# A graph-attention block on 8 cores: the graph layer is rewritten to one four-bank score group and four shared work banks

## The chip, the cores and the metric

The kernel runs on all 8 cores of one Trainium2 chip. Each core works on 16 of the 128 graphs and none talks to another. The time of a run is the device time of its slowest core, in microseconds. The profile shows one execution on one core (core 2 unless another is named); its clock starts with the span.

## What is computed

Each graph has 128 nodes with 256 features. Three attention layers (4 heads of 64) with a mask come first, each with a residual and a layer norm. The fourth layer is the graph layer, and it is the one that changes:

```
m    = x @ map_w.T + map_b                       # 8 heads of 32 features
n    = m / max(|m| per head, 1e-8);  cos = n @ n.T, zero where masked
q, k = m @ q_w.T + q_b,  m @ k_w.T + k_b
p    = softmax(q @ k.T / sqrt(32), masked) * keep
adj  = (cos > 0.1) * p
out  = relu((adj @ (x @ gcn_map_w.T + gcn_map_b)) @ gcn_W.T / (adj.sum(-1) + 1))
x    = layernorm(x + out)
```

The kernel folds the map weights into the query and key weights, and gcn_W into the value weights, ahead of this layer.

## The kernel before

A core's 16 graphs are 8 units of two graphs (GB = 2); unit u belongs to stream u % 2. Every engine has its program written out by hand, and semaphores tie them together. There is no scheduler: what stands in a loop of an engine's block is the order in which that engine runs. The attention layers come first, and the last of their units (LAST) overlaps with the first unit of the graph layer (here the handover).

For one unit the graph layer does this. TensorE (PE) transposes the rows of x; ScalarE (ACT) writes the high half xt_hi and VectorE (DVE) the remainder xt_lo, since every projection is three fp32r products (hi·hi, hi·lo, lo·hi). PE projects the map rows, the values, q and k. From the map rows come the squares (m_square), their sums per head (head_squares, DVE), the logarithm and the exponential that make the inverse norm (inverse_norms, ACT), a product on GpSimd (normalised, POOL: norm_cap, then n_rows), transposes on PE (transpose_m) and a copy on ACT (m_out) into m_rows. Then come the products of 32 rows: q with k (the scores) and n with n (the cosines), for 8 heads and two graphs.

The 8 heads are taken in two halves of four, and each half in two pairs of heads. A pair p is the unit of work of the score chain:

- pairs(half, p): 8 products into banks 2p and 2p + 1 of the stream's own four banks of PSUM (L682)
- graph_maxima: 4 masked maxima on DVE (L1233)
- graph_exps: 4 exponentials on ACT (L961)
- gate: 4 threshold multiplications on DVE (L1243)
- transpose_gates: 4 transposes of 128 by 128 on PE (L691), copied out by gt0 (DVE, L1252) and gt1 (ACT, L973)

Once both halves are through, gated_values multiplies the gates with the values (L708, four column groups), out_copy (ACT, L981), transpose_out (PE, L719) and output_rows (DVE, L1275) follow, then the residual, the statistics and the norm.

The loop over steps works at one time on three units: `new` (projections and norms), `second` (its pairs) and `third` (its output). PSUM has eight banks, and each stream owns four. Since the streams have separate banks, the first pair of the new unit is put on PE ahead of the last gate transposes of the unit before it:

```
if new:
    pairs(*new, 0, 0)
if second:
    transpose_gates(*second, 1, 0)
    transpose_gates(*second, 1, 1)
```

Of the kernel before, what the change touches and what calls it, by code (L numbers as in the profile page):

```python
# [22 lines left out]
P = 128  # L23
# [10 lines left out]
def build(nc, x, adj, attn_w, attn_bo, gcn_w, gcn_cols, gcn_map_rows, gcn_tail, out):  # L34
# [13 lines left out]
    WM, WMQ, WMK, WG = range(4)  # L48
    RAW_MT, RAW_M, RAW_QT, RAW_KT = range(4)

    with ExitStack() as ctx:
# [16 lines left out]
        value_rows = sb("value_rows", [P, D])  # L68
# [6 lines left out]
        map_rows = sb("map_rows", [P, D])  # L75
# [21 lines left out]
        m_raw = per_stream("m_raw", [P, GF])  # L97
# [25 lines left out]
        gates_t = [[probs_t_all[:, s, half].rearrange("p (b h i) -> p b h i", b=GB, h=H) for half in range(2)]  # L123
                   for s in range(STREAMS)]
        probs_t = [gates_t[s][0] for s in range(STREAMS)]
# [6 lines left out]
        GT_BANK = ((0, 2), (0, 3))  # L132
        XT_BANK = (1, 0)
        HP = P // 2

        def gate_column(half, p, i):

            return (i % GB) * 2 + i // GB if (half, p) == (1, 1) else i
# [50 lines left out]
        m_psum, m_ready, sq_ready = sems("m_psum"), sems("m_ready"), sems("sq_ready")  # L189
        m_raw_ready, norm_cap_ready = sems("m_raw_ready"), sems("norm_cap_ready")  # L190
        mt_psum, ss_ready, ss_log_ready = sems("mt_psum"), sems("ss_ready"), sems("ss_log_ready")
        inv_norm_ready, n_ready = sems("inv_norm_ready"), sems("n_ready")

        pair_psum = [sems(f"pair{p}_psum") for p in range(2)]
        gate_ready = [sems(f"gate{b}_ready") for b in range(GB)]
        gt_psum = [sems(f"gt{b}_psum") for b in range(GB)]
        gt_ready = [sems(f"gt{b}_ready") for b in range(GB)]
        g_out_psum = sems("g_out_psum")
        out_t_ready = sems("out_t_ready")
        out_rows_psum = sems("out_rows_psum")  # L200
        scale_step = sems("scale_step")
        scaled_ready = sems("scaled_ready")
# [38 lines left out]
        def _(sp):  # L241
# [20 lines left out]
            def load_graph_weights():  # L262
# [5 lines left out]
                sp.dma_start(map_rows[:], gcn_map_rows).then_inc(graph_raw_loaded, 16)  # L268
# [36 lines left out]
        def _(pool):  # L305
            credit(pool, n_ready, norm_cap_ready)
# [74 lines left out]
            def normalised(t, s):  # L381


                pool.wait_ge(inv_norm_ready[s], t + FULL)
                pool.tensor_scalar(norm_cap[s][:], inv_norm[s][:], INV_NORM_MAX, 1.0, ALU.min, ALU.mult).then_inc(norm_cap_ready[s], 1)
                pool.wait_ge(norm_cap_ready[s], t + FULL)
                pool.wait_ge(m_raw_ready[s], t + FULL)
                pool.wait_ge(mt_psum[s], t + FREED)
                pool.tensor_tensor(n_rows[s][:].rearrange("p b (h d) -> p (b h) d", d=DK),  # L389
                                   m_raw[s][:].rearrange("p (h d) -> p h d", d=DK),  # L390
                                   norm_cap[s][:].unsqueeze(2).to_broadcast([P, GB * GH, DK]), ALU.mult).then_inc(n_ready[s], 1)

            def output_sum(t, s):

                pool.wait_ge(scaled_ready[s], t + FULL)
# [6 lines left out]
            normalised(*unit(0))  # L402
            norm_rows(LAST - 1, 1)
            norm_rows(LAST, 0)


            for step in range(UNITS + 3):
                new, second, third, fourth = (unit(step - lag) for lag in range(4))
                if new and new != unit(0):
                    normalised(*new)  # L410
                if fourth and fourth != unit(UNITS - 1):
                    norm_rows(ATTN_ITS + fourth[0], fourth[1])
                if second and second != unit(UNITS - 1):
                    output_sum(*second)
                if step == 0:

                    norm_rows(LAST, 1)
# [3 lines left out]
        def _(pe):  # L421
# [186 lines left out]
            def graph_transpose_x(t, s):  # L608

                wait_x(pe, ATTN_ITS + t, s)  # L610
                if (t, s) == unit(0):

                    pe.wait_ge(probs_ready[0][s], LAST + FULL)
                elif t == 0:

                    pe.wait_ge(y_ready[s], ATTN_ITS + FREED)
                else:

                    pe.wait_ge(gate_ready[0][s], t * 2 + FREED)
                transpose_rows(s, XT_BANK[(t, s) == unit(0)], x_rows[:, t, s]).then_inc(xt_psum[s], 1)  # L620

            def wait_xt(t, s):

                pe.wait_ge(xt_hi_ready[s], ATTN_ITS + t + FULL)
                pe.wait_ge(xt_lo_ready[s], ATTN_ITS + t + FULL)

            def graph_project_m(t, s):

                wait_xt(t, s)
                pe.wait_ge(gt_ready[1][s], t * 3 + FREED)  # L630
                project_rows(s, 3, xt[s], WM, g_part).then_inc(m_psum[s], 1)

            def graph_project_q(t, s):

                wait_xt(t, s)
                pe.wait_ge(gt_ready[0][s], t * 2 + FREED)
                project_t(s, 0, WMQ, g_part).then_inc(q_psum[s], 1)

            def graph_project_k(t, s):

                wait_xt(t, s)
                if (t, s) == unit(0):
                    pe.wait_ge(y_ready[s], ATTN_ITS + FREED)
                project_t(s, 1, WMK, g_part).then_inc(k_psum[s], 1)

            def transpose_m(t, s):


                pe.wait_ge(scaled_ready[s], t + FREED)
                pe.wait_ge(k_ready[s], ATTN_ITS + t + FULL)  # L650
                pe.wait_ge(n_ready[s], t + FULL)
                for b in range(GB):
                    for c in range(DC):
                        for a in range(2):
                            last = transpose_half(s, 1, c * GB + b, n_rows[s][:, b, c * P:(c + 1) * P], a)
                last.then_inc(mt_psum[s], 1)

            def graph_values(t, s):

                pe.wait_ge(m_raw_ready[s], t + FULL)  # L660
                project_rows(s, 3, xt[s], WG, g_part).then_inc(v_psum[s], 1)

            def pairs(t, s, half, p):

                if half == 0:

                    pe.wait_ge(q_ready[s], ATTN_ITS + t + FULL)
                    pe.wait_ge(k_ready[s], ATTN_ITS + t + FULL)
                    pe.wait_ge(m_ready[s], t + FULL)
                    if p == 1:  # L670
                        pe.wait_ge(v_ready[s], ATTN_ITS + t + FULL)
                elif p == 0:

                    pe.wait_ge(gt_ready[0][s], t * 2 + FULL)
                else:

                    pe.wait_ge(gt_ready[1][s], t * 3 + FULL)
# [746 lines left out]
```

## Time and profile before

| | |
|---|---|
| times of three runs | 387.11 (median), 385.01, 421.9 us |
| span of the profiled execution, slowest core | 384.0 us (cores: 382.3 to 384.0) |
| the profiled execution's own time beside its span | not listed apart; the median lies 3.1 us above the span, the lowest 1.0 us |
| PE busy, share of the span | 351.0 us, 91% |
| DVE | 274.3 us, 71% |
| ACT | 259.2 us, 67% |
| POOL | 133.1 us, 35% |
| granted clock, mean of each core | 0.976 to 0.984 |
| cores whose clock is under 1.00 in a part of 230 to 250 us | 1, 4 and 6 |

Busy time of PE is modelled for pipelined products, so that 91% doesn't mean that it can do no more. In a timeline the columns are start, duration, engine, line, operation, what is written and read, how many in a row, and in brackets the idle time ahead of it with what ended it.

### The profile page before, as it was taken

The page shows a single profiled execution, that of the slowest core. Times are in us where ns is not written, and L with a number is a line of the kernel's source. Part 1 is how long each engine was busy: PE and PEld are TensorE (multiplying, and loading weights), DVE is VectorE, ACT ScalarE, POOL GpSimd, SP SyncE. Part 2 cuts the span into 40 slices and gives each one's busy share as a digit, 9 for nine tenths or more (in the row PEclk, how much of TensorE's full clock was granted, in tenths as well). Part 3 has the DMA queues.
Part 4 walks back from the last instruction along what each step waited for, and adds up shares of the span by engine and source line. Part 5 has one row for each costly group of instructions (what it writes and reads, how often), then busy time and mean ns, then how long its engine had stood idle before and what let it go on. Part 6 is the DMA issues. An engine that isn't in the chain of part 4 may idle for free.

```text
span 384.0 us, 11380 instructions; the slowest of 8 cores (382.3 to 384.0 us)
## 1 busy us (share of the span) xinstructions
PE 351.0 (91%) x3964; PEld 319.8 (83%) x3964; DVE 274.3 (71%) x1312; ACT 259.2 (67%) x957; POOL 133.1 (35%) x195
## 2 busy tenths in 40 slices
PE   7799999999999999999999998889898989898862
PEld 6799999999999999999999997778776868777641
DVE  3567888776788877766776685767677686868863
ACT  1486776777777777686766765758576756667751
POOL 1244665444565554323352424102030312222121
PEclk9999999999999999999999999999999999999955
DMA  7810000040000006000000000000000000000002
GB/s 183 259 41 2 2 3 1 21 106 3 2 2 3 2 3 163 8 2 1 3 3 2 3 3 0 2 3 3 3 0 29 6 27 27 3 29 3 27 6 79
DMA packets 11960, 10.18 MB, mean 27 GB/s; under 512 B 2944, under 2 KB 11904, under 8 KB 11904
## 3 DMA queue, kind: packets, MB, share of 16 engines
q1 hardware_dynamic: 11904, 9.46, 8.8%
q8 instruction: 32, 0.52, 0.6%
q14 instruction: 24, 0.20, 0.2%
HBM read 7.36 MB, written 2.10 MB: 25 GB/s over the span
## 4 chain that ended last, share of the span: by engine, by line
PE 69%; DVE 10%; issue 7%; ACT 6%; POOL 5%; DMA 2%; SPq 0%; DVEq 0%; POOLq 0%; ACTq 0%
PE psum L431 43%; PE psum L463 7%; PE psum L530 6%; PE psum L507 6%; ACT probs_all L961 4%; DVE probs_all L1243 3%; PE psum L691 3%; DVE probs_all L1233 2%; DMA raw_w<-in_attn_w 2%; POOL y_sum L397 2%; POOL n_rows L389 2%; DVE scaled L1275 1%; DVE v_rows L1220 1%; PE psum L547 1%; PE psum L719 1%
## 5 line engine op out<-in xcount | busy, mean ns | idle before, releaser
L853 ACT ACTIVATE probs_all<-probs_all,neg_max 128x128 f32<-128x128 f32 x192 | 74.1, 390 | 1.6 <-DVE neg_max L1077 1.6
L961 ACT ACTIVATE probs_all<-probs_all,neg_max 128x128 f32<-128x128 f32 x128 | 49.7, 392 | 21.8 <-DVE neg_max L1233 21.8
L330 POOL TENSOR_TENSOR probs_all<-probs_all,rcp 128x512 f32<-128x512 f32 x24 | 25.0, 1040 | 92.5 <-DVE rcp L1087 92.5
L351 POOL TENSOR_SCALAR x_rows<-y_sum,neg_mean,rstd 128x256 f32<-128x256 f32 x62 | 38.9, 635 | 50.2 <-ACT rstd L879 50.2
L1077 DVE CUSTOM_DVE_ANT_0 probs_all<-psum,attn_mask 128x128 f32<-128x128 f32 x192 | 42.4, 285 | 0.0
L853 ACT ACTIVATION_READ_ACCUMULATOR probs_all<-probs_all,neg_max 128x1 f32 x192 | 36.3, 189 | 0.0
L870 ACT ACTIVATE ot_hi<-psum 128x512 fp32r<-128x512 f32 x24 | 14.3, 597 | 32.4 <-PE psum L530 32.4
L1233 DVE CUSTOM_DVE_ANT_0 probs_all<-psum,graph_mask 128x128 f32<-128x128 f32 x128 | 29.6, 286 | 8.4 <-PE psum L682 7.9
L1243 DVE SCALAR_TENSOR_TENSOR probs_all<-psum,probs_all 128x128 f32<-128x128 f32 x128 | 30.6, 286 | 6.0 <-ACT probs_all L961 5.7
L691 PE MATMUL psum<-ident,probs_all 128*128 128x128 f32 x128 | 21.9, 296 | 13.8 <-DVE probs_all L1243 13.4
L339 POOL TENSOR_TENSOR x_keep<-x_rows,bias_rows 128x512 f32<-128x512 f32 x24 | 31.1, 1297 | 5.2 <-DMA bias_rows<-in_attn_bo 3.6
L1096 DVE COPY probs_t_all<-psum 128x512 f32<-128x512 f32 x24 | 16.6, 691 | 22.7 <-PE psum L463 22.7
L397 POOL TENSOR_TENSOR y_sum<-scaled,x_rows 128x512 f32<-128x512 f32 x7 | 9.0, 1282 | 67.2 <-DVE scaled L1275 67.2
L691 PEld LDWEIGHTS psum<-ident,probs_all 128*128 128x128 f32 x128 | 14.0, 145 | 20.6 <-DVE probs_all L1243 19.6
L431 PE MATMUL psum<-xt_hi,w_hi 128*128 128x256 f32 x128 | 27.5, 296 | 0.7 <-DVE xt_lo L1065 0.6
L431 PE MATMUL psum<-xt_hi,g_hi 128*128 128x256 f32 x128 | 27.7, 298 | 0.0
L818 ACT ACTIVATE xt_hi<-psum 128x512 fp32r<-128x512 f32 x24 | 14.3, 597 | 19.1 <-PE psum L463 19.0
L507 PE MATMUL psum<-kt,qt 64*128 64x128 f32 x384 | 26.8, 279 | 0.0
L1087 DVE RECIPROCAL rcp<-row_sum 128x4 f32<-128x4 f32 x48 | 8.5, 177 | 25.1 <-ACT probs_all L853 25.1
L530 PE MATMUL psum<-probs_t_all,v_rows 128*64 128x128 f32 x384 | 26.3, 279 | 0.0
L431 PE MATMUL psum<-xt_lo,g_hi 128*128 128x256 f32 x128 | 25.8, 283 | 0.0
L431 PE MATMUL psum<-xt_lo,w_hi 128*128 128x256 f32 x128 | 25.7, 282 | 0.0
(125 smaller groups left out, 1053.7 us busy)
## 6 DMA issues: line engine op xcount, KB each, us to landing
x_rows<-in_x SPq DMA_DIRECT2D x8, 256.0 KB, 5.1
raw_w<-in_attn_w SPq DMA_DIRECT2D x2, 1024.0 KB, 7.6
out<-x_rows SPq DMA_DIRECT2D x8, 256.0 KB, 2.3
raw_w<-in_gcn_w SPq DMA_DIRECT2D x1, 1024.0 KB, 7.4
raw_w<-in_attn_w SPq DMA_DIRECT2D x2, 256.0 KB, 4.7
raw_w<-in_attn_w SPq DMA_DIRECT2D x1, 512.0 KB, 7.8
bias_rows<-in_attn_bo SPq DMA_DIRECT2D x3, 128.0 KB, 2.7
mask_words<-in_adj SPq DMA_DIRECT2D x8, 32.0 KB, 5.5
```

The lines of the kernel that those rows point to most:

```text
L339: pool.tensor_tensor(x_keep[s][:].rearrange("p (b f) -> p b f", b=GB), x_rows[:, it % NT, s], bias_rows[:].unsqueeze(1).to_broadcast([P, G ...
L351: last = pool.tensor_scalar(x_rows[:, it % NT, s, b], y_sum[s][:, b * D:(b + 1) * D], neg_mean[s][:, b:b + 1], rstd[s][:, b:b + 1], ALU.ad ...
L431: last = pe.matmul(dst, left[a](c), right[b](c), start=(k == 0), stop=(k == n - 1))
L463: return pe.transpose(psum[s][:, bank + a, o * HP:(o + 1) * HP], rows[half], ident[half, half])
L507: last = pe.matmul(psum[s][:, SC0 + r, o:o + N], qt[s][rows, c, b * N:(b + 1) * N], kt[s][rows, c, b * N:(b + 1) * N], start=True, stop=True)
L530: last = pe.matmul(psum[s][r * DH:(r + 1) * DH, WK0, o:o + N], v_rows[s][:, v:v + DH], probs_t[s][:, r, c * GB + b, :], start=True, stop=True)
L691: last = pe.transpose(psum[s][:, GT_BANK[half][p], o:o + N], probs[s][:, p, i, :], ident[:])
L853: last = act.activation(probs[s][:, b, h, :], probs[s][:, b, h, :], ACT.Exp, scale=-1.0, bias=neg_max[s][:, b * H + h:b * H + h + 1], accu ...
L961: last = act.activation(probs[s][:, p, i, :], probs[s][:, p, i, :], ACT.Exp, scale=-1.0, bias=neg_max[s][:, p * 4 + i:p * 4 + i + 1], accu ...
L1077: last = dve.tensor_tensor_reduce(probs[s][:, r, h, :], psum[s][:, SC0 + r, h * N:(h + 1) * N], attn_mask[:, it % NT, s, h % GB], 1.0, FAR ...
L1233: last = dve.tensor_tensor_reduce(probs[s][:, p, i, :], psum[s][:, 2 * p + q, b * N:(b + 1) * N], graph_mask[:, t, s, b], 1.0, FAR, ALU.ad ...
L1243: last = dve.scalar_tensor_tensor(probs[s][:, p, i, :], psum[s][:, 2 * p + q, o:o + N], THRESHOLD, probs[s][:, p, i, :], ALU.is_gt, ALU.mu ...
```

## The change

The graph layer is written anew on all engines; the attention layers stay. PSUM is no longer split by stream in this layer: one half (WORK, four banks) takes every projection, transpose and output of every unit, and the other half (SCORE, four banks) takes the products of 32 rows of one half unit at a time.

- A `job(u, half)` issues all 16 products of a half in one go, four row groups beside each other, one bank for each, and signals once. It waits until the last gate of the job before it is done, for SCORE is the only score group.
- Map rows and values come from one product with 512 moving columns (`graph_map_value`), one graph at a time, since WM and WG now lie side by side. One DVE addition with a 512-wide bias replaces two.
- The squares move from ACT to POOL (`squares`); `normalised` does its product in two instructions of 256.
- Gates and rows of x are transposed as halves of 64 rows (16 and 8 instructions) instead of whole blocks (8 and 4).
- maxima, exponentials and gates are signalled head by head. The first job of a new unit comes in the next step, after the norms of that unit are in m_rows.
- In the handover the projections of unit 0 stand in another order between the pieces of the last attention unit.

```
             def pairs(t, s, half, p):
-                for left, right, base in ((qt, kt, 0), (m_rows, m_rows, GB * N)):
-                    for b in range(GB):
-                        for r in (2 * p, 2 * p + 1):
...
+            def job(u, half):
+                s = u % 2
                 if half == 0:
+                    pe.wait_ge(g_q_ready, u + 1)
+                    pe.wait_ge(g_k_ready, u + 1)
+                    pe.wait_ge(g_n_ready, u + 1)
...
+                    pe.wait_ge(job_gate, 4 * (2 * u + half))
+                for left, right, o in ((qt, kt, 0), (m_rows, m_rows, GB * N)):
                     for b in range(GB):
+                        nodes = slice(b * N, (b + 1) * N)
+                        for r in range(4):
+                            rows = slice(r * DK, (r + 1) * DK)
+                            last = pe.matmul(SCORE[:, r, o + b * N:o + (b + 1) * N], left[s][rows, half, nodes],
                                              right[s][rows, half, nodes], start=True, stop=True)
+                last.then_inc(job_psum, 1)
...
+            def graph_map_value(u, b):
...
+                split_product(
+                    WORK[:, b, :],
+                    [lambda c, v=v: v[:, c, b * N:(b + 1) * N] for v in xt[s]],
+                    [lambda c, w=w: w[:, WM:WG + 1, c, :] for w in g_part]).then_inc(g_mv_psum, 1)
...
+            for step in range(1, UNITS + 2):          # PE
+                new, cur, old = step, step - 1, step - 2
...
+                    graph_transpose_x(new)
+                    job(cur, 0)
+                    transpose_gates(old, 1)
+                    graph_map_value(new, 0)
+                    gated_values(old)
+                    graph_map_value(new, 1)
+                    transpose_out(old)
+                    job(cur, 1)
+                    transpose_gates(cur, 0)
+                    graph_project_q(new)
+                    graph_project_k(new)
+                    transpose_n(new)
...
+                # ACT, the second half of a step
+                    graph_exps(cur, 1, 2)
+                    graph_q(new)
+                    graph_exps(cur, 1, 3)
+                    inverse_norms(new)
+                    graph_k(new)
+                    graph_n(new)
...
+            graph_transpose_x(0)                      # PE, the handover
             transpose_probs(LAST, 0)
             scores(LAST, 1)
             weighted_values(LAST, 0)
             pe.wait_ge(fused_ready, 5)
+            graph_map_value(0, 0)
             project_out(LAST, 0, LAYERS - 1)
             transpose_probs(LAST, 1)
+            graph_map_value(0, 1)
             weighted_values(LAST, 1)
+            graph_project_q(0)
             project_out(LAST, 1, LAYERS - 1)
+            graph_project_k(0)
+            transpose_n(0)
```

The first place is PE between the projections of a new unit and its first products, in the middle of the layer. Before (psum0 and psum1 are the streams' banks, n_rows1 the rows that are transposed):

```order
L682 MATMUL psum0<-m_rows0 128x128 x4
L463 MATMUL psum1<-ident,n_rows1 128x64 x8
L431 MATMUL psum1<-g_hi,xt_hi1 128x256 x2
L431 MATMUL psum1<-g_lo,xt_hi1 128x256 x2
L431 MATMUL psum1<-g_hi,xt_lo1 128x256 x2
L431 MATMUL psum1<-g_hi,xt_hi1 128x256 x2
L431 MATMUL psum1<-g_lo,xt_hi1 128x256 x2
L431 MATMUL psum1<-g_hi,xt_lo1 128x256 x2
L682 MATMUL psum1<-kt1,qt1 128x128 x4
L682 MATMUL psum1<-m_rows1 128x128 x4
L691 MATMUL psum0<-ident,probs_all 128x128 x8
L439 MATMUL psum0<-ident,x_rows 128x128 x4
```

The same place on PE now (psum0 is WORK, psum1 is SCORE; L471 are transposes of half blocks, L439 projections, L694 the job):

```order
L439 MATMUL psum0<-xt_lo1,g_hi 128x256 x2
L439 MATMUL psum0<-xt_hi1,g_lo 128x256 x2
L471 MATMUL psum0<-ident,n_rows1 128x64 x8
L471 MATMUL psum0<-ident,x_rows 128x64 x8
L694 MATMUL psum1<-kt1,qt1 128x128 x8
L694 MATMUL psum1<-m_rows1 128x128 x8
L471 MATMUL psum0<-ident,probs_all 128x64 x16
L439 MATMUL psum0<-g_hi,xt_hi0 128x512 x2
```

The value projection that stood behind the transposes of n is gone from there, and all that follows the projections is short transposes and the job; the last gate transposes of the unit before now stand behind the job.

The second place is ACT in the second half of a step. Before:

```order
L952 ACTIVATE log_sq<-head_sq,floor_col 128x16 [waits ss_ready1,n_ready1]
L954 ACTIVATE inv_norm<-log_sq 128x16 [waits ss_log_ready1]
L934 ACTIVATE qt<-psum,fused_b 128x256 [waits q_psum1,pair1_psum1,pair0_psum1]
L934 ACTIVATE qt<-psum,fused_b 128x256
L961 ACTIVATE probs_all,row_sum<-probs_all,neg_max 128x128 [waits max0_ready0]
L961 ACTIVATE probs_all,row_sum<-probs_all,neg_max 128x128
L961 ACTIVATE probs_all,row_sum<-probs_all,neg_max 128x128 [waits max0_ready0]
L961 ACTIVATE probs_all,row_sum<-probs_all,neg_max 128x128
L917 ACTIVATE m_rows<-psum 128x2x4x64 [waits mt_psum1,pair1_psum1,pair0_psum1]
```

ACT there now (L972 are the exponentials, the last two of the half unit first):

```order
L937 ACTIVATE qt<-psum,fused_b 128x256 x2
L972 ACTIVATE probs_all,row_sum<-probs_all,neg_max 128x128 x2
L956 ACTIVATE log_sq<-head_sq,floor_col 128x16
L958 ACTIVATE inv_norm<-log_sq 128x16
L946 ACTIVATE kt<-psum,fused_b 128x256 x2
L963 ACTIVATE m_rows<-psum 128x2x4x64
```

The inverse norms stood ahead of the second half's exponentials and now stand behind the last of them.

## Rows read from the trace of the kernel before

**Rows 1.** Busy time in four units: us, PE, PEld, DVE, ACT, POOL busy (instructions), PEclk
```profile
252.90:324.05 71.15, 62.46 (x706) 53.73 (x708) 52.81 (x312) 47.63 (x186) 14.16 (x21) 1.00 0.03 9
```

**Rows 2.** Timeline, ACT: the same step of two units in a row
```profile
306.26 0.60 ACT L811 ACTIVATE xt_hi<-psum 128x512 fp32r<-128x512 f32 x1 [1.37 <-PE psum L439]
...
324.05 0.60 ACT L811 ACTIVATE xt_hi<-psum 128x512 fp32r<-128x512 f32 x1 [1.37 <-PE psum L439]
```

**Rows 3.** Timeline, DVE and ACT at the first pair of a unit
```profile
306.89 0.69 DVE L1058 TENSOR_TENSOR xt_lo<-psum,xt_hi 128x512 fp32r<-128x512 f32 x1 [1.88 <-ACT xt_hi L811]
...
307.50 0.16 DVE L1260 TENSOR_TENSOR total<-gate_sum,row_sum 128x16 f32<-128x16 f32 x1
...
308.20 0.29 DVE L1233 CUSTOM_DVE_ANT_0 probs_all<-psum,graph_mask 128x128 f32<-128x128 f32 x1
...
309.17 0.40 ACT L961 ACTIVATE probs_all<-probs_all,neg_max 128x128 f32<-128x128 f32 x1 [1.76 <-DVE neg_max L1233]
```

**Rows 4.** Timeline: a pair and the DVE step behind it, projections, gated values
```profile
299.89 0.71 PE L682 MATMUL psum<-kt,qt 32*128 32x128 f32 x8
...
300.44 0.61 PE L682 MATMUL psum<-m_rows 32*128 32x128 f32 x8
...
301.24 0.29 DVE L1233 CUSTOM_DVE_ANT_0 probs_all<-psum,graph_mask 128x128 f32<-128x128 f32 x1 [0.80 <-PE psum L682]
...
312.14 0.41 PE L431 MATMUL psum<-xt_lo,g_hi 128*128 128x256 f32 x2
...
312.38 0.41 PE L431 MATMUL psum<-xt_hi,g_lo 128*128 128x256 f32 x2
...
360.10 0.64 PE L708 MATMUL psum<-probs_t_all,v_rows 128*32 128x128 f32 x16
```

**Rows 5.** Timeline, from the inverse norm of a unit to its m_rows
```profile
316.85 0.30 ACT L952 ACTIVATE log_sq<-head_sq,floor_col 128x16 f32<-128x16 f32 x1
...
317.18 0.22 ACT L954 ACTIVATE inv_norm<-log_sq 128x16 f32<-128x16 f32 x1
...
317.49 0.27 POOL L385 TENSOR_SCALAR norm_cap<-inv_norm 128x16 f32<-128x16 f32 x1 [1.36 <-ACT inv_norm L954]
...
317.84 1.05 POOL L389 TENSOR_TENSOR n_rows<-m_raw,norm_cap 128x512 f32<-128x512 f32 x1
317.88 0.84 ACT L934 ACTIVATE qt<-psum,fused_b 128x256 f32<-128x256 f32 x2 [0.48 <-PE psum L431]
...
318.60 0.40 ACT L961 ACTIVATE probs_all<-probs_all,neg_max 128x128 f32<-128x128 f32 x1
...
319.04 0.46 PE L463 MATMUL psum<-ident,n_rows 64*128 64x64 f32 x8 [0.19 <-POOL n_rows L389]
...
320.15 0.58 ACT L917 ACTIVATE m_rows<-psum 128x512 f32<-128x512 f32 x1
...
320.62 0.39 ACT L961 ACTIVATE probs_all<-probs_all,neg_max 128x128 f32<-128x128 f32 x1
```

**Rows 6.** Core 6 by windows: us, PE busy (instructions), PEclk, DMA share, GB/s
```profile
237.00:238.00 1.00, 0.16 (x4) 1.00 0.00 0
...
239.00:240.00 1.00, 1.00 (x6) 0.50 0.00 0
...
241.00:242.00 1.00, 0.84 (x5) 0.65 0.00 0
```

**Rows 7.** Timeline of core 2: a pair at the low clock
```profile
366.81 1.22 PE L682 MATMUL psum<-kt,qt 32*128 32x128 f32 x8 [0.69 <-ACT probs_t_all L973]
...
369.07 0.29 DVE L1233 CUSTOM_DVE_ANT_0 probs_all<-psum,graph_mask 128x128 f32<-128x128 f32 x1 [1.23 <-PE psum L682]
```

**Rows 8.** Timeline: last attention probabilities, first maxima of unit 0 and unit 7
```profile
227.26 0.69 DVE L1090 TENSOR_TENSOR probs_all<-probs_all,rcp 128x512 f32<-128x512 f32 x1
...
238.22 0.28 DVE L1233 CUSTOM_DVE_ANT_0 probs_all<-psum,graph_mask 128x128 f32<-128x128 f32 x1
...
359.18 0.29 DVE L1233 CUSTOM_DVE_ANT_0 probs_all<-psum,graph_mask 128x128 f32<-128x128 f32 x1
```

More of the change, by code:

```diff
@@ L401, in _ @@
             normalise(LAST, 1)
-            normalised(*unit(0))
             norm_rows(LAST - 1, 1)
+            squares(0)
             norm_rows(LAST, 0)
[L407 to L415, printed above, removed]
+            normalised(0)
+            for step in range(1, UNITS + 3):
+                new, old, older = step, step - 2, step - 3
+                if 0 <= older < UNITS - 1:
+                    norm_rows(ATTN_ITS + older // STREAMS, older % STREAMS)
+                if new < UNITS:
+                    squares(new)
+                if 0 <= old < UNITS - 1:
+                    output_sum(old)
+                if new < UNITS:
+                    normalised(new)
+                if step == 1:
                     norm_rows(LAST, 1)
@@ L654, in transpose_m @@
                         for a in range(2):
[L655 to L663, printed above, removed]
[L665 to L678 removed]
+                            last = transpose_half(0, 0, c * GB + b, x_rows[:, t, s, b, c * P:(c + 1) * P], a)
@@ new lines, in transpose_n @@
+            def transpose_n(u):
+                s = u % 2
+                pe.wait_ge(n_rows_ready, u + 1)
+                if u == 0:
+                    pe.wait_ge(ot_lo_ready[0], LAST + FULL)
+                else:
+                    pe.wait_ge(gates_low_ready, 2 * u - 1)
+                    pe.wait_ge(gates_high_ready, 2 * u - 1)
+                for b in range(GB):
+                    for c in range(DC):
+                        for a in range(2):
+                            last = transpose_half(0, 2, c * GB + b, n_rows[s][:, b, c * P:(c + 1) * P], a)
+                last.then_inc(g_n_psum, 1)
@@ L927, in graph_q, with graph_xt_hi @@
-            def graph_q(t, s):
-                for p in range(2):
-                    act.wait_ge(pair_psum[p][s], t * 2 + FREED)
-                act.wait_ge(q_psum[s], ATTN_ITS + t + FULL)
+            def graph_xt_hi(u):
+                s = u % 2
+                act.wait_ge(g_xt_psum, u + 1)
+                if u < 2:
+                    act.wait_ge(v_psum[s], LAST + FULL)
+                else:
+                    act.wait_ge(g_k_psum, u - 1)
+                act.activation(halves(xt[s][HI][:].rearrange("p c n -> p (c n)")),
+                               WORK[:, 0:2, 0:GB * P].rearrange("p a (g i) -> p a g i", i=HP), ACT.Copy) \
+                   .then_inc(g_xt_hi_ready, 1)
@@ L966, in gt1 @@
[L966 to L982 removed]
+                last.then_inc(g_k_ready, 1)
```

624 lines of the change are left out of this document (301 added, 323 removed).

## The prediction

> **What bounds the kernel now.** I read the busy times of the graph layer first, then the timeline of one unit. In steady state a unit takes 17.79 us [rows 2], and four of them take 71.15 us [rows 1]. In those PE is busy for 62.46 us (modelled), DVE for 52.81 and ACT for 47.63: per unit DVE works 13.2 us and ACT 11.9 us, and neither is full. PE isn't either: by starts, two projection products of 256 columns take 0.24 us [rows 4], and a pair (16 instructions, from 299.89 to 301.05) takes 0.87 us of issue and a last 0.29. By such starts the 48 projection products are 5.8, four pairs 3.5, gated values 0.8, all transposes 2.8: PE issues about 13 us of work per unit. So the layer is bound by no engine but by a ring of waits: products, maxima, exponentials, gates, transposes, with the norms of the next unit woven in. The question for the change is what ring it makes.
>
> **The walk through a new step.** I write time 0 where ACT is free behind the last exponentials of unit `cur`. The ring has four parts.
>
> A, from there to the first maxima of the next unit. ACT now does the logarithm only here. It takes 0.33 (316.85 to 317.18), then 0.31 until POOL starts, 0.35 until n_rows, 1.05 for the product, which is two instructions now (I add 0.05), 0.15 to the transposes [rows 5]; those take 0.46 and some 0.1 to reach ACT, and m_rows 0.58 and 0.05 to reach PE. Together 3.4 us: the job starts. It has 16 products, 32 instructions in the trace (a pair's 8 products are 16). Its duration no row shows. If four row groups run at once as the four column groups of gated_values do, half of the two-group rate halves the time: 0.87 of issue instead of 1.74; gated_values supports it, with 16 instructions in 0.64 against 1.16 for a pair's 16 [rows 4]. The other end is the rate of now, 1.74. I take 0.9 to 1.2, nearer the column groups, since 128 columns of weights are loaded here and only 32 there. With 0.29 for the last and 0.19 until DVE starts (301.05 to 301.24) the first maxima can start at 3.4 + 1.35 = 4.75. They also wait for xt_lo of the unit after, which DVE has ahead of them: ACT does m_rows (0.47 until its next, [rows 5]), the two small steps of the layer norm (0.5), then xt_hi, 0.63 to xt_lo [rows 3], 0.61 for it (306.89 to 307.50): 5.0. So A = 5.0.
>
> B, DVE in half 0, from the first maxima to the last gate. Four maxima take 0.84, so eight take 1.7, and eight gates the same; one copy of gates 0.6, two additions of map and value 0.6 each, the output scale 0.70 (307.50 to 308.20) [rows 3]. Sum 5.9. ACT has 3.1 + 0.5 + 0.5 to do beside it and is hidden. B = 5.9.
>
> C, to the first exponential of half 1: gate to PE 0.15, job 1.35, two maxima and their latency 0.55 (four take 0.97, 308.20 to 309.17 [rows 3]). C = 2.05. Before, this was hidden: the other pair stood in other banks. With one score group there is nothing else in flight.
>
> D, ACT in half 1: eight exponentials at 0.385, q at 0.72 (317.88 to 318.60 [rows 5]), one copy of gates at 0.5. D = 4.3.
>
> The ring: 5.0 + 5.9 + 2.05 + 4.3 = 17.25 us against 17.79. Products that are done sooner, the 512-column projections (12 instead of 24, the same columns: some 0.1 us less in all), the squares that leave ACT (0.5) and the half transposes (8 take 0.46 with their end [rows 5]) save work: PE falls from 13 to about 10.5 us per unit. But none of it is in the ring except the job; it buys idle time. The squares on POOL cost about 1.3 there, and DVE asks for their sum only late in half 1: nothing.
>
> A rule bears on the job. The Trainium skill (TensorE: Matmul & The Clock Gate, Packing small matmuls — row/col tiling) has four row groups of 512 columns at 3.07 times one, not 4. By it, as an estimate, issue would be about 1.15 us instead of 0.87 and the ring 0.3 to 0.5 longer. The gated values speak for the shorter time, and the sum doesn't use the page.
>
> **The clock.** PE idles where it didn't before. In ring time, job 1 starts at 11.0 and ends at 12, transposes until 12.6, q and k until 15.5; then nothing until the transposes of n, 2.2 into the next ring, which is 19.4. That is a gap of 4 us, then 0.6 us of small transposes, then a wait for m_rows until the next job: some 5 us with almost no work, in every unit. On core 6 of the kernel before, PE had only a pair, four transposes and a wait of about a microsecond at the start of the layer, 0.16 busy at 237 to 238, and by 239 the clock was at 0.50; it came back within 241 to 242, once projection products had run at half speed without a gap [rows 6]. Cores 1 and 4 show the same, the other five went through this place at full clock, and core 2 fell only in its tail, where a pair is at half speed at 366.81 [rows 7]. So a much smaller hole than the new one is enough. I expect 1.2 GHz once in each unit, from within the gap until the first map/value projections have run for a while.
>
> What it costs: a pair's 16 instructions took 2.26 us from start to DVE at the low clock [rows 7] against 1.35. At four groups the 32 of a job take the same, so A grows by 0.85 to 5.9. Behind it stand 16 half transposes (0.5 more) and the map/value products (0.44 instead of 0.22 each) until the clock is back; DVE, in B, then waits for the gates and the second map/value sum, 0.3 to 0.9. The ring is 18.4 to 19.1; with a job between 0.9 and 1.2 I take 18.7.
>
> **The handover.** Before, the first maxima of unit 0 start at 238.22 [rows 8]. In the new order the transposes of the last probabilities wait for 227.95 (227.26 + 0.69) and PE idles, since the value projection that filled this is behind them. Then 0.5, map/value 1.4, weighted values 1.0, q 1.45: 232.3. ACT has graph_q(0) and a norm ahead of the last ot_hi, to 233.8; ot_hi 0.6, ot_lo 0.7: 235.1; the output projection 1.45, k 1.45, transposes of n and x 0.6, m_rows and k on ACT meanwhile: the job starts at 239.6, and with xt_lo in the way the first maxima at 241.0. This costs 2.8.
>
> **The sum.** First maxima of unit 0 at 241.0; the first ring has no old unit, 17.3; six rings of 18.7 are 112.2; then the tail. Before, the tail is 384.0 - 359.18 = 24.8 us [rows 8], mostly at the low clock; walked in the same way at the low clock the new one is 25 (one job less per half, one wait more). 241.0 + 17.3 + 112.2 + 25 = 395.5 us of span, 11.5 more than 384.0. The median of the runs is 3.1 above the profiled span, so the time is 387.1 + 11.5, rounded to **398 us**.
>
> **Rivals.** First, the clock stays up (the gap is filled better than my walk has it, or the small transposes in it are enough). Then 241.0 + 16.0 + 6 x 17.25 + 23.5 = 384.0: no change, 387 us. For it: the slots of PE are from my own durations, and on five of eight cores the small hole passed; against it: 4 us of nothing. Chance 0.25. This is also the other side: the ring of 17.25 is shorter than 17.79, and it decides from there. If in addition DVE's sum B is shorter than its parts and the handover costs nothing, a ring of 16.5 would give 238.2 + 15.3 + 99 + 23.3 = 375.8, so 379 us, faster by 2.1%. Chance 0.08.
>
> Second, four row groups don't run beside each other, and a job issues at the rate of now: 0.87 more in C, and at the low clock 2 more in A. The ring is 21 to 21.5, the span 241.5 + 19.5 + 128 + 27 = 416, the time 419. Against it stands the gated values row. Chance 0.07.
>
> Third, the clock doesn't come back within a unit, for the job and short transposes break up the dense stretch. Then all of the map/value work is at half speed, B grows by 3 and the q and k projections by 1.4 each: a ring of 22, and 425 us. For it: in the tail of before it never came back. Against it: six projections, gated values and six more in a row. Chance 0.05.
>
> **How the numbers follow.** The forecast case has 0.55 and spans 393 to 404 us for rings of 18.2 to 19.4 and a handover of 1 to 4. Less than 2% can't be told from no change by a measurement of this kernel, so the borders are 379.4 and 394.8. Of the forecast case 0.08 lies under 394.8; with the first rival and the part below it that gives 0.33 for no change. Slower by over 2%: 0.47 + 0.07 + 0.05, with 0.01 for other mishaps, is 0.60. Faster: 0.07. The range, 385 to 410, holds the forecast case and the first rival's 387 and leaves out the ends.
>
> **What would show it.** The granted clock in windows of the layer falls to 0.5 once per unit, over the transposes of n; the transposes' rows have an idle time of 3 to 4 us ahead, ended by POOL n_rows. The period of xt_hi is 18 to 19.4. A job has 32 instructions in 1.2 to 1.5 us at full clock. ACT waits for the first maxima of half 1 by 3 us. Unit 0's maxima start near 241. I am wrong if the clock row reads 1.00 all through, or if the period is under 17.5 at the low clock: then the walk has too many waits in a row.

## The result: 5.3% slower, with the clock of PE down in every unit

| | before | after |
|---|---|---|
| median | 386.6 us | 406.6 us |
| ratio of the times | 1 | 1.053 [1.049, 1.057] |
| span of the profiled execution, slowest core | 384.0 us (core 2) | 404.4 us (core 7; cores 400.5 to 404.4) |
| granted clock, mean of each core | 0.976 to 0.984 | 0.905 to 0.923 |

One run of each kernel, 421.9 and 424.3 us, is a slow one, and the ratio is taken without them. The forecast was 398 us, 11 us more than before; the measured loss is 20 us. The sign and the range of 385 to 410 hold. On the profiled spans the loss is 20.4 us, and it divides at two points of the trace, the first maxima of unit 0 and those of unit 7 [rows 8]. Timeline of core 7 after, the same two places (L1234 is graph maxima now):

```profile
242.46 0.29 DVE L1234 CUSTOM_DVE_ANT_0 probs_all<-psum,graph_mask 128x128 f32<-128x128 f32 x1
...
378.45 0.29 DVE L1234 CUSTOM_DVE_ANT_0 probs_all<-psum,graph_mask 128x128 f32<-128x128 f32 x1 [5.01 <-PE psum L694]
```

Up to unit 0: 242.46 against 238.22, 4.2 us. Seven units: 135.99 against 120.96, 15.0 us. Tail: 404.4 - 378.45 = 25.95 against 24.8, 1.1 us. So three quarters of it lies in the units. The first of the three differs much between cores: unit 0 starts at 239.45 to 242.63 us on the eight cores, 3.3 us later than before in the mean. The page of after, its busy line, the granted clock in 40 slices, the chain that ended last and the costliest group:

```profile
PE 344.4 (85%) x4028; PEld 311.7 (77%) x4028; DVE 270.7 (67%) x1312; ACT 253.4 (63%) x941; POOL 142.5 (35%) x211
...
PEclk9999999999999999999999988686969698969555
...
PE 59%; issue 22%; POOL 7%; ACT 5%; DVE 4%; DMA 2%; SPq 0%; DVEq 0%; POOLq 0%; ACTq 0%
...
L972 ACT ACTIVATE probs_all<-probs_all,neg_max 128x128 f32<-128x128 f32 x128 | 49.7, 391 | 44.7 <-DVE neg_max L1234 44.7
```

PE, DVE and ACT are busy for less time than before (only POOL, which took over the squares, for 9 us more), and yet the kernel is longer: work was saved where nobody waited for it. The exponentials of the graph layer wait 44.7 us for maxima, where it was 21.8 before. The row PEclk turns to 8, 6 and 9 in slices of 10 us: the clock is down in a part of each unit. The steady stretch answers to [rows 1], and the step of a unit to [rows 2] (ACT, the same step of two units in a row):

```profile
257.40:356.80 99.40, 73.83 (x924) 61.52 (x924) 64.00 (x390) 56.40 (x226) 25.09 (x40) 0.83 0.04 12
```
```profile
317.55 0.58 ACT L924 ACTIVATE xt_hi<-psum 128x512 fp32r<-128x512 f32 x1
...
337.78 0.58 ACT L924 ACTIVATE xt_hi<-psum 128x512 fp32r<-128x512 f32 x1
```

That is five units in 99.4 us, 19.9 us each, against 17.79. From 245 to 360 us PE idles 18.1 us ahead of six groups of transposes of n, by the grouped lines of that stretch: 2.2 us ahead of the first two and 3.4 ahead of the other four. The timeline of one such place, to be held against [rows 5]:

```profile
313.89 0.30 ACT L956 ACTIVATE log_sq<-head_sq,floor_col 128x16 f32<-128x16 f32 x1
...
314.88 1.19 POOL L392 TENSOR_TENSOR n_rows<-map_value,norm_cap 128x256 f32<-128x256 f32 x2
...
316.12 0.46 PE L471 MATMUL psum<-ident,n_rows 64*128 64x64 f32 x8 [3.45 <-POOL n_rows L392]
...
316.63 0.60 ACT L963 ACTIVATE m_rows<-psum 128x512 f32<-128x512 f32 x1 [1.46 <-PE psum L471]
...
317.48 1.24 PE L694 MATMUL psum<-kt,qt 32*128 32x128 f32 x16 [0.65 <-ACT m_rows L963]
...
319.63 0.29 DVE L1234 CUSTOM_DVE_ANT_0 probs_all<-psum,graph_mask 128x128 f32<-128x128 f32 x1 [0.78 <-PE psum L694]
```

And the granted clock there, in windows as in [rows 6] (us, PE busy and instructions, clock, DMA share, GB/s):

```profile
313.00:314.00 1.00, 0.00 (x0) 1.00 0.00 0
...
316.00:317.00 1.00, 0.71 (x16) 1.00 0.00 0
317.00:318.00 1.00, 0.52 (x8) 0.54 0.00 0
...
322.00:323.00 1.00, 1.00 (x4) 0.50 0.00 0
323.00:324.00 1.00, 1.00 (x18) 0.54 0.00 0
324.00:325.00 1.00, 1.00 (x30) 1.00 0.00 0
```

PE has nothing for 3.45 us, then two groups of short transposes, a wait of 0.65 and the job; the clock goes from 2.4 to 1.2 GHz at about 317 and is back at 324. In the units of this core it falls between 0.5 us before and 1.2 us after the transposes of n start. In units 0 and 1 it falls once more, at 248.8 and 269.3 us, 1.6 us behind the start of the half 1 job. The projections and the gated values of that stretch run at half speed, and two engines wait for them:

```profile
321.57 1.05 PE L439 MATMUL psum<-g_lo,xt_hi 128*128 128x512 f32 x2
...
323.40 1.30 PE L726 MATMUL psum<-probs_t_all,map_value 128*32 128x128 f32 x32
...
324.78 0.60 ACT L986 ACTIVATE out_t<-psum 128x512 f32<-128x512 f32 x1 [1.71 <-PE psum L726]
324.85 0.69 DVE L1210 TENSOR_TENSOR map_value<-psum,row_bias 128x512 f32<-128x512 f32 x1 [2.24 <-PE psum L726]
```

The other two waits of the ring, at full clock: the job of half 1, whose first maxima start 1.25 us behind its first product, and ACT's wait ahead of the exponentials of half 1.

```profile
307.81 0.73 PE L694 MATMUL psum<-kt,qt 32*128 32x128 f32 x16 [1.30 <-DVE probs_all L1245]
308.36 0.62 PE L694 MATMUL psum<-m_rows 32*128 32x128 f32 x16
...
309.06 0.29 DVE L1234 CUSTOM_DVE_ANT_0 probs_all<-psum,graph_mask 128x128 f32<-128x128 f32 x1 [0.69 <-PE psum L694]
...
309.60 0.40 ACT L972 ACTIVATE probs_all<-probs_all,neg_max 128x128 f32<-128x128 f32 x1 [3.68 <-DVE neg_max L1234]
```

### The profile page after: what moved, and what is told of

It reads as the page before. It is cut to its first block, busy times and chain, and to the rows that moved or that the text cites. A ratio compares the mean times of both kernels' runs of the same rounds, so it can differ in the third digit from the quotient of the medians.

```text
span 404.4 us, 11343 instructions; the slowest of 8 cores (400.5 to 404.4 us)
## 1 busy us (share of the span) xinstructions
PE 344.4 (85%) x4028; PEld 311.7 (77%) x4028; DVE 270.7 (67%) x1312; ACT 253.4 (63%) x941; POOL 142.5 (35%) x211
## 4 chain that ended last, share of the span: by engine, by line
PE 59%; issue 22%; POOL 7%; ACT 5%; DVE 4%; DMA 2%; SPq 0%; DVEq 0%; POOLq 0%; ACTq 0%
PE psum L439 36%; PE psum L471 7%; PE psum L538 6%; PE psum L515 5%; POOL n_rows L392 2%; DMA raw_w<-in_attn_w 2%; POOL y_sum L403 2%; POOL square L380 2%; PE psum L694 1%; ACT probs_all L972 1%; ACT m_rows L963 1%; PE psum L726 1%; PE psum L555 1%; POOL x_rows L344 1%; DVE probs_all L1245 1%
## 5 line engine op out<-in xcount | busy, mean ns | idle before, releaser
L972 ACT ACTIVATE probs_all<-probs_all,neg_max 128x128 f32<-128x128 f32 x128 | 49.7, 391 | 44.7 <-DVE neg_max L1234 44.7
L1234 DVE CUSTOM_DVE_ANT_0 probs_all<-psum,graph_mask 128x128 f32<-128x128 f32 x128 | 28.8, 286 | 16.7 <-PE psum L694 16.6
L471 PE MATMUL psum<-ident,probs_all 64*128 64x64 f32 x640 | 31.3, 245 | 5.4 <-DVE probs_all L1245 4.5
L471 PEld LDWEIGHTS psum<-ident,probs_all 64*128 64x128 f32 x640 | 26.4, 156 | 8.6 <-DVE probs_all L1245 4.7
L380 POOL TENSOR_TENSOR square<-map_value 128x512 f32<-128x512 f32 x8 | 8.3, 1039 | 60.6 <-DVE map_value L1210 60.6
L439 PE MATMUL psum<-xt_hi,g_hi 128*128 128x256 f32 x128 | 29.1, 311 | 0.0
L439 PE MATMUL psum<-xt_hi,w_hi 128*128 128x256 f32 x128 | 27.6, 297 | 1.0 <-DVE xt_lo L1062 0.6
L694 PE MATMUL psum<-kt,qt 32*128 32x128 f32 x256 | 15.7, 375 | 14.3 <-DVE probs_all L1245 10.0
L439 PE MATMUL psum<-xt_lo,g_hi 128*128 128x256 f32 x128 | 26.9, 293 | 0.0
L439 PE MATMUL psum<-xt_hi,g_lo 128*128 128x256 f32 x128 | 26.7, 292 | 0.0
```

Of the source, the lines that this page charges most:

```text
L439: last = pe.matmul(dst, left[a](c), right[b](c), start=(k == 0), stop=(k == n - 1))
L471: return pe.transpose(psum[s][:, bank + a, o * HP:(o + 1) * HP], rows[half], ident[half, half])
L972: last = act.activation(job_probs[half][:, b, r], job_probs[half][:, b, r], ACT.Exp, scale=-1.0, bias=neg_max[half][:, b * 4 + r:b * 4 + r ...
L1234: last = dve.tensor_tensor_reduce(job_probs[half][:, b, r], SCORE[:, r, b * N:(b + 1) * N], graph_mask[:, t, s, b], 1.0, FAR, ALU.add, ALU ...
```

## The experiments

In the edits below, `if` lines that only guard the first and last units are left out. The theory (A): each unit is one ring of waits, and the hole ahead of the transposes of n lowers PE's clock, which lengthens the ring by 2 us and more. Rivals: the ring alone, at any clock, is the loss; or the products of four row groups are.

**Fill the hole.** 14 products of the identity with itself, which nobody reads, between the k projection and the transposes of n. They first wait until their bank has been read:

```
                     graph_project_k(new)
+                    keep_busy(new, 14)     # ident x ident into WORK bank 2, result unused
                     transpose_n(new)
```

> The changed kernel, with 14 products of a 128 by 128 identity added on PE in each step, behind the k projection and ahead of the transposes of n, into a work bank that nobody uses then; their result is not used. In the trace of the changed kernel PE stands for 3.45 us there and the granted clock falls to 0.5 once per step. Theory A (the low clock makes the ring of waits longer, the rest is the ring itself): the clock stays at 1.00 in the steps, the period of a unit goes from 19.9 to 17.2 to 17.6 us, and the span from 404 to 385 to 389. Theory B (the low clock is only a sign of PE's idle time, and the single score group alone makes the loss): the clock stays up too, but the period stays above 19.3 and the span above 400, since PE wasn't what the ring waited for.

Measured: 390.1 us, ratio to before 1.0084 [1.0053, 1.0116]. Adding 28 instructions to each unit gave back 16.5 of the 20 us. Timeline of core 7, the filled hole:

```profile
306.54 3.29 PE L668 MATMUL psum<-ident 128*128 128x128 f32 x28
...
310.16 0.46 PE L471 MATMUL psum<-ident,n_rows 64*128 64x64 f32 x8 [0.33 <-POOL n_rows L392]
...
311.51 0.73 PE L701 MATMUL psum<-kt,qt 32*128 32x128 f32 x16 [0.64 <-ACT m_rows L971]
...
312.80 0.28 DVE L1242 CUSTOM_DVE_ANT_0 probs_all<-psum,graph_mask 128x128 f32<-128x128 f32 x1
```

Two windows of this core over one unit show the clock at 1.00:

```profile
300.00:310.00 10.00, 8.54 (x105) 1.00 0.00 0
310.00:320.00 10.00, 7.92 (x136) 1.00 0.08 29
```

xt_hi starts at 276.77 and, four units later, at 346.42: 17.41 us a unit. So the ring at full clock is shorter than the 17.79 of before, as the walk had it, and the clock is what the change lost. What is left of 3.5 us lies in the handover: on this core the first maxima of unit 0 start at 244.58, 6.4 us later than before, while from there to those of unit 7 (364.96) it takes 120.4 us against 121.0, and the tail is 24.3 against 24.8.

**The norms early.** The other way to close the hole is to take away what it waits for. head_squares goes ahead of the maxima of half 1 on DVE, the inverse norms ahead of the exponentials of half 1 on ACT:

```
 # DVE                                        # ACT
+   head_squares(new)                         +   inverse_norms(new)
    job_maxima(cur, 1, 0)                         graph_exps(cur, 1, 0)
...
    job_gates(cur, 1, 1)                          graph_exps(cur, 1, 3)
-   head_squares(new)                         -   inverse_norms(new)
    job_gates(cur, 1, 2)                          graph_k(new)
```

> The changed kernel with the sums of squares on DVE moved ahead of the maxima of the second half, and the inverse norms on ACT ahead of its exponentials; nothing else. Then n_rows is there before k is projected, and the transposes of n don't wait. Theory A (the serial path from the last exponential through log, exp, POOL, PE and ACT to the next job is in the ring): 2 to 2.5 us less per unit; if the clock still falls in the shorter hole the period is about 17.5 and the span 386 to 392, if it stays up 15.3 to 15.8 and 370 to 375. Theory B (the ring waits for the single score group, and the norms run beside it): no change, 402 to 406.

Measured: 386.5 us, ratio 1.0000 [0.9983, 1.0018], 20 us less than after. The period is 17.0. But on core 5 the clock still falls once per unit from 271 us on, for some 3 us. In windows of this core:

```profile
303.00:304.00 1.00, 0.00 (x0) 1.00 0.00 0
304.00:305.00 1.00, 0.36 (x8) 1.00 0.00 0
305.00:306.00 1.00, 0.87 (x20) 0.73 0.00 0
306.00:307.00 1.00, 1.00 (x24) 0.50 0.06 16
307.00:308.00 1.00, 1.00 (x20) 0.50 0.41 142
308.00:309.00 1.00, 1.00 (x6) 0.56 0.35 120
```

Here the transposes of n start at 302.25, ahead of the empty window: n is ready in time, and the hole has moved behind it, where PE waits until ACT has read k out of the bank of x (timeline of core 5):

```profile
304.64 0.46 PE L471 MATMUL psum<-ident,x_rows 64*128 64x64 f32 x8 [1.93 <-ACT kt L946]
```

**Both.** The early norms and 7 products.

> Both edits: the sums of squares and inverse norms early, and 7 products of the identity behind the k projection (result not used). Theory A: the clock stays at 1.00, the period is 15.2 to 16, the span 370 to 376, faster than the kernel before. Theory B: as the one with the filling alone, within 1 us per unit.

Measured: 376.8 us, ratio 0.9758 [0.9722, 0.9795], faster than both kernels. The period is 15.5 (271.74 to 333.76 in four units).

**Two row groups at a time.** The first experiment with the 16 products of a job in the order of row groups 0 and 1, then 2 and 3:

```
-                for left, right, o in (...):
-                    for b in range(GB):
...
-                        for r in range(4):
+                for pair in ((0, 1), (2, 3)):
+                    for left, right, o in (...):
+                        for b in range(GB):
...
+                            for r in pair:
```

> The kernel with the 14 filling products, and in each job the products of row groups 0 and 1 issued first and then those of 2 and 3, so that two row groups are in flight and not four. If four groups run beside each other as the trace has it (32 instructions in 0.9 us of issue), a job now takes 0.87 us more at full clock, the second job of a unit puts all of it into the ring and the first one about 0.6: 1.5 us per unit, 11 to 13 us in all above the kernel with the filling alone. If PE's weight loads or its queue set the rate, less than 3 us.

Measured: 404.8 us, 14.7 more than with the first experiment. The job now lasts 1.71 us (299.35 to 301.06) where it lasted 1.18 (311.51 to 312.69). From 276 to 309 us the clock of this core reads 1.00, and the unit in there takes 18.47 us (xt_hi at 280.95 and 299.42) against 17.41: 1.06 more, two jobs of 0.53, and 8.5 us in 8 units. The rest comes with the clock, which falls again in some units (mean 0.948 to 0.970, against 0.963 to 0.980). I had expected 0.87 for a job. The timeline of core 7 shows why it is less: the cosines of row groups 0 and 1 (m_rows) and the scores of 2 and 3 (kt, qt) start in between each other, so that a part of the job still has four row groups in flight.

```profile
299.86 0.31 PE L702 MATMUL psum<-m_rows 32*128 32x128 f32 x2
299.91 0.38 PE L702 MATMUL psum<-kt,qt 32*128 32x128 f32 x2
```

So four row groups do run beside each other. That the whole loss came near the expected 11 to 13 us is partly chance: the jobs cost less than I said, and the clock added to it.

**The same 14 products in another hole**, where PE waits for the gates of half 0:

```
                     transpose_out(old)
                 if cur < UNITS:
+                    if new < UNITS and old >= 0:
+                        for _ in range(14):
+                            pe.matmul(WORK[:, 2, 0:P], ident[:], ident[:], start=True, stop=True)
                     job(cur, 1)
```

> The changed kernel with the same 14 identity products (results unused) in another hole: in units 1 to 6 of the layer, behind transpose_out of the old unit and ahead of the half 1 job, where PE waits for the gates of half 0. The hole ahead of the transposes of n stays empty. Theory A (the clock falls because PE has nothing between the k projection and the transposes of n, so it is that place which counts, not how much PE does in a unit): the clock still falls once in each unit at the same place, the period stays at 19.5 to 20.5 us and the time at 405 to 410 us. Rival (what counts is PE's total load: any 14 products more keep the clock up): the period falls to about 17.4 and the time to 390 us, as with the first filler.

Measured: 412.7 us, ratio 1.070 [1.065, 1.075]; 21.0 us a unit. The clock falls at the old place (core 1):

```profile
299.10 0.46 PE L471 MATMUL psum<-ident,n_rows 64*128 64x64 f32 x8 [3.43 <-POOL n_rows L392]
```
```profile
300.00:301.00 1.00, 0.54 (x16) 0.93 0.07 16
301.00:302.00 1.00, 1.00 (x24) 0.50 0.00 0
```

The direction is theory A's, the size is missed by 3 us: I took the products for shorter than they are. They last 3.29 us and keep the job back to 311.44, when the last gate had started at 309.33. More work on PE does not hold the clock; work in the hole does.

**The handover.** On top of early norms and 7 products, ACT writes the last ot_hi first:

```
+            ot_hi(LAST, 1)
             graph_q(0)
             rstd_of(LAST, 0)
-            ot_hi(LAST, 1)
```

> Early norms and 7 filler products (376.8 us) with one edit more: in the handover ACT writes the last ot_hi ahead of q of unit 0 and of the layer norm's small step. If the late handover (first maxima of unit 0 4 us later than in the kernel before) comes from ot_hi standing behind these two, the last output projection starts some 2 us earlier, the first maxima with it, and the time is 373.5 to 375.5 us. Rival (PE's q projection or the DVE steps ahead of ot_lo set the start anyway): 376 to 377.5 us.

Measured: 374.5 us, ratio 0.9709 [0.9684, 0.9733]. Without the edit ot_hi started at 232.90 and xt_hi of unit 1 at 240.47; with it they start at 230.97 and 237.77 (the slowest core of each run). That is 2.7 us in the traces and 2.2 in the medians, as expected.

**The half 1 job in two pieces.**

```
+                for group in (range(4),) if half == 0 else (range(2), range(2, 4)):
+                    if half == 1:
+                        pe.wait_ge(job_gate, 8 * u + 2 * group[0] // 2 + 2)
...
+                    last.then_inc(job_psum, 1)      # one signal for each piece
```

> Early norms and 7 filler products (376.8 us) with the half 1 job in two pieces: heads 0 and 1 as soon as their gates of half 0 are done, heads 2 and 3 behind the last gate, each piece signalled by itself. Half 0 stays one job. Tests term C of the ring: if ACT's wait ahead of half 1 (3.2 us) is in the ring, DVE has its first maxima of half 1 right behind the gates, 1.2 us earlier, the period falls from 15.5 to 14.2 to 14.8 us and the time to 366 to 372 us. Rival (another ring of nearly the same length stands behind it, through the projections, the norms and the transposes of n): the period stays at 15.1 to 15.5 and the time at 374 to 378 us; or the pieces with two row groups cost PE 0.9 us in each unit and give it back.

> Both edits, the half 1 job in two pieces and ot_hi early in the handover. They are at different places, so their gains should add up: between 363 and 370 us if each is worth what its theory says, 374 to 377 if neither is.

Measured: 375.9 us for the split alone, ratio 0.9745 [0.9721, 0.9770], and 374.9 us with the handover, 0.9700 [0.9667, 0.9733]. The handover alone gave 374.5, so the split adds nothing to it. The period stays at 15.5: the rival was right. The timeline of the split says who took the place of the wait:

```profile
309.66 1.04 POOL L380 TENSOR_TENSOR square<-map_value 128x512 f32<-128x512 f32 x1 [5.91 <-DVE map_value L1222]
...
310.74 0.69 DVE L1231 TENSOR_REDUCE head_sq<-square 128x16 f32<-128x512 f32 x1
...
311.34 0.28 DVE L1248 CUSTOM_DVE_ANT_0 probs_all<-psum,graph_mask 128x128 f32<-128x128 f32 x1
311.52 0.31 ACT L967 ACTIVATE log_sq<-head_sq,floor_col 128x16 f32<-128x16 f32 x1 [3.23 <-DVE head_sq L1231]
```

The squares on POOL, which cost nothing while the sum was asked for late, are now ahead of head_squares, and this is ahead of the maxima.

**Two maxima first.** In the kernel with both edits, DVE does the first two maxima of half 1 ahead of head_squares, and ACT the first exponentials ahead of the inverse norms; and the same once more without the 7 products.

> The split job and the early ot_hi (374.9 us), and now DVE does the first two maxima of half 1 ahead of head_squares, and ACT the first exponentials of half 1 ahead of the inverse norms. In the trace of the split job the first piece was done at 309.8 us, but DVE took head_squares first (310.74, behind the squares of POOL until 310.70), and the first maxima came at 311.34; so the split found another wait in its place. If that is why it gained nothing, the period falls by 0.5 to 0.9 us from 15.5 and the time to 369 to 372 us. Rival (the period is set by another engine's own work: from 311.5 to 318.5 ACT had no wait there, PE none of over 0.4): 374 to 376 us.

> The same without the 7 filler products. In the split kernel n_rows was ready at 313.7, 1 us before the k projection ended at 314.7, so PE would have no hole there: the transposes of n wait only for PE. If a hole on PE is what lowers the clock, it stays at 1.00 in the steady units without any filler, and the time is that of the run with the filler or up to 3 us less. Rival (it is the kind of work, short products and transposes for 2 us, that lowers the clock, hole or not): the clock falls once per unit and the time is 380 us or more.

Measured: 373.8 us, ratio 0.9672 [0.9641, 0.9702], the best of the study, but within the error of the run before it. The gain of 0.5 us a unit and more that I expected did not come: the period is 15.42, against 15.51. ACT begins half 1 8.66 us behind xt_hi, where it began at 9.15, and gives 0.4 of that back, for it stops for head_sq behind the first exponentials. From there ACT has work without a long wait until the next xt_hi, and DVE goes from the last gates of half 0 to the first maxima of half 1 without a wait for the job. By this trace the 15.4 us are the order of steps on DVE and ACT; no run tests it.

Without the products: 380.1 us, ratio 0.9841 [0.9818, 0.9864], 16.8 us a unit where the clock falls, which it does once in most units. I had expected no hole; there is one, behind the transposes of n. Timeline and windows of core 5:

```profile
314.93 0.46 PE L471 MATMUL psum<-ident,n_rows 64*128 64x64 f32 x8
...
317.17 0.46 PE L471 MATMUL psum<-ident,x_rows 64*128 64x64 f32 x8 [1.78 <-ACT kt L949]
```
```profile
318.00:319.00 1.00, 1.00 (x32) 0.81 0.00 0
319.00:320.00 1.00, 1.00 (x20) 0.50 0.00 0
320.00:321.00 1.00, 1.00 (x6) 0.50 0.74 262
321.00:322.00 1.00, 1.00 (x4) 0.50 0.00 0
```

The same place three units earlier, on the same core:

```profile
268.16 0.46 PE L471 MATMUL psum<-ident,x_rows 64*128 64x64 f32 x8 [1.77 <-ACT kt L949]
```
```profile
267.00:268.00 1.00, 0.00 (x0) 1.00 0.00 0
...
270.00:271.00 1.00, 1.00 (x18) 1.00 0.00 0
```

The hole is as long, the work about it is the same, and the clock stays at 1.00 until 284 us; this unit takes 15.34 us (268.82 to 284.16), no longer than with the products. On six of the other seven cores, too, one unit passes in this way (15.3 to 15.4 us), and so do single units in the run with the early norms. So this run does not tell a hole from the kind of work, as it was meant to. It shows that the clock can fall behind 1.78 us of nothing with short transposes about it, but not that it must, and what decides between the two stays open. With 7 products between k and n, which are not faster for anyone, it did not fall there, and they are worth 6.3 us here.

## Why the prediction was right, and where it was not

The ring of after at the low clock, log to log of two units in a row (313.89 to 334.12), and of the filled kernel at full clock (307.93 to 325.35), beside the terms of the prediction:

| term | predicted, full clock | measured, filled | predicted, clock down | measured, after |
|---|---|---|---|---|
| A, to the first maxima | 5.0 | 4.87 | 5.9 | 5.74 |
| B, DVE in half 0 | 5.9 | 6.33 | 6.2 to 6.8 | 8.27 |
| C, gate to exponential of half 1 | 2.05 | 1.92 | 2.05 | 1.93 |
| D, ACT in half 1 | 4.3 | 4.30 | 4.3 | 4.29 |
| ring | 17.25 | 17.42 | 18.7 | 20.23 (mean of five 19.9) |

**Right.** The change does make one ring, it is 0.4 us shorter than the old period at full clock, and the clock falls in each unit at the hole ahead of the transposes of n; [rows 6] and [rows 7] were the evidence, and the filler showed it. The saved work brought nothing: at full clock the kernel is at 390.1 us, not below the one before. A, C and D hit within 0.2 us. But the forecast had only 11.5 of the 20.4 us of span, and all three of its parts were too short on the slowest core; the range is wide enough to hold that.

**The step that failed** is B with the clock down, "until the first map/value projections have run for a while", sized at 0.3 to 0.9 us. Measured is 1.94 over the filled kernel (8.27 against 6.33). I let the clock come back during the first projections; it stays down for 7 us, through all of map_value(new, 0) and half of the gated values of the old unit. The first map/value sum goes into the buffer that these gated values read, so it waits for them, and it stands ahead of the gates of three heads on DVE: 2.24 us of idle time at L1210, against 0.49 in the filled kernel. The sum for B had no wait in it; without this one B is 6.03 and 5.84 us, the 5.9 of the sum. So this wait was missing from the sum at full clock too, only smaller. By the windows the clock is down for some 7 us in four of the five units from 277 to 362 us and for 3.5 in the fifth, whose period is 19.04 where those of the three ahead of it are 19.7 to 20.2. The mean is 1.2 above the forecast; in all, the seven units hold 6.5 of the 8.9 us of span that the forecast lacked. The row that could have told me was the tail in [rows 7], where the clock never came back; I used it only for a rival of 0.05.

**The handover** was forecast at 2.8 and cost 4.2 on the slowest core. On the mean of the cores the cost is 3.3; the profiled core is one of the late ones. The walk had ot_hi behind q and the norm until 233.8, which the trace confirms (233.45). But it let the output projection run at full speed. PE idled 2.71 us ahead of it, and behind this hole the clock fell: all but the first of its six groups of two instructions took 0.63 us instead of 0.40, and half of the k projection too. **The tail** cost 1.1 against 0.2.

**Four row groups.** A job of 32 instructions runs from 307.81 to 308.98 (308.36 + 0.62), 1.17 us, where a pair of 16 took 1.16 [rows 4]. Twice the work in the same time: issue is 0.90 and the lower of my two figures, 0.87, is the one that holds. The Trainium skill (TensorE: Matmul & The Clock Gate, Packing small matmuls — row/col tiling) states 3.07 times one for four row groups of 512 columns, and my estimate from it was 1.15. For products of 32 rows by 128 columns the measured 0.90 decides against this estimate; no run here has a single row group to hold against the 3.07 itself. From there DVE starts at 1.25 instead of 1.35.

**The rivals.** The clock staying up was given 387 us; with the clock held up by hand it is 390. The two-group rate in a job was given 419 and is out. The clock that never comes back within a unit was given a ring of 22: the mean of 19.9 lies between this and the forecast. Of the signs named, the job (1.25 us) and the hole (3.45) are as said, and the windows nearly, for units 0 and 1 have a further fall; the period is 0.5 over its range, ACT waits 3.68 instead of 3, and unit 0 is 1.5 late.

## What to carry to other kernels

When a rewrite saves work on an engine that is not in the ring, ask what the engine does with the time: here it left PE an empty stretch of 2.2 to 3.5 us in each unit, and filling that stretch gave back 16.5 of the 20 us lost. Draw the ring (who waits for whom, once around) before counting busy time, and put late in the order only what nobody needs early; here the small steps of the inverse norm (one on DVE, two on ACT), moved ahead of eight maxima and eight exponentials, were worth 20 us, as much as the whole loss. Where the hole can't be closed, products that nobody reads close it, but only in the hole itself, and they should not be longer than it: in the wrong place 3.29 us of them cost 6 us in all.

## What the runs showed of the hardware

- The clock fell at holes of 2.2 to 3.45 us, and in most units also behind one of 1.78 us with short transposes before and after; in some units it passed a hole of the same 1.77 to 1.93 us with the same work about it. With holes of 0.33 and 0.64 us around the same transposes and the same job it stayed at 1.00.
- How long it stays down differs from unit to unit in one execution: 7 us from 317, with PE busy without a gap from 318, and 3.5 from 337.
- 14 fp32 products of 128 by 128 by 128 are 28 instructions in the trace and take 3.29 us, 0.117 each, in both kernels that have them.
- A 128x512 product of POOL with itself takes 1.04 us, where I had reckoned with 1.3; the product for n in two instructions of 256 takes 1.19, against 1.05 in one [rows 5].
